# Cross attention interleaved with the next batch's self-attention front

## What was changed

Batch b's cross attention now runs beside batch b+1's front. The front is cut into 32 TensorE slots, one behind each half of a cross pair's scores, with tables that say in which pair VectorE and ScalarE do their part. Cross scores take banks 0 and 1, one half of the context for both units of a pair; the front takes banks 2 and 3. The last cross units, the sums and the output projection go into the next batch's middle. The first front and the last cross attention stand alone outside the loop. Self-attention's queries lie four heads to 128 rows (`q_s`), and a score matmul reads a head's 32 rows. The ring has four rows; rotary has its own buffer with one `rot_b`; the norms' root is taken on GpSimd instead of ScalarE; the last two context key groups stand in the middle; x2 is stored from SyncE's queue; `w_qkv` is loaded before `w_k`.

```diff
+OUT_FROM, V_FROM, V_SELF = 3, 11, 5
+N_NORM = N_COS + N_HYP
+NP = NU // 2
+NRING = 4
 ROOT_AT, LN_AT = 8, 13
 RECIP_AT = 15
+
+
+FRONT_PE = {0: [("turn_in", 0), ("turn_in", 1)],
+            **{2 + 2 * j + i: [("qkv", j, i)] for j in range(3 * NT) for i in range(2)},
+            **{14 + 2 * g + i: [("keys", g, i)] for g in range(4) for i in range(2)},
+            **{22 + g: [("turn_qk", g)] for g in range(3 * NT)},
+            **{28 + 2 * g + i: [("keys", 4 + g, i)] for g in range(2) for i in range(2)}}
+FRONT_DVE = {0: [("act_in", 0), ("act_in", 1)], 2: [("rotate", 0)], 3: [("rotate", 1)],
+             4: [("add_squares", 0)], 5: [("rotate", 2), ("add_squares", 1)], 6: [("rotate", 3), ("add_squares", 2)],
+             7: [("add_squares", 3), ("close_sums", 0)], 8: [("factors", 0)],
+             9: [("scale_qk", 0), ("scale_qk", 1)], 10: [("scale_qk", 2), ("scale_qk", 3)],
+             12: [("keys_turned", 0)], 13: [("keys_turned", 1)]}
+FRONT_ACT = {4: [("values", 0)], 7: [("values", 1)], 8: [("keys_out", 0)], 9: [("keys_out", 1)],
+             10: [("keys_out", 2)], 11: [("keys_out", 3), ("turned", 0)], 12: [("turned", 2)],
+             13: [("turned", 3)], 14: [("turned", 5)], 15: [("keys_out", 4)], 16: [("keys_out", 5)]}
...
-        q_m = sb("q_m", [P, H + N_HYP, S])
+        q_s = sb("q_s", [P, KC + 1, S])
         q_t = sb("q_t", [P, KC, S])
-        ring = sb("ring", [TT, 6, SC])
-        neg_s = ring[:, 0:3, :]
+        ring = sb("ring", [TT, NRING, SC])
+        flat = ring[:].rearrange("p i n -> p (i n)")
+        neg_s = flat[:, 0:3 * S].rearrange("p (i n) -> p i n", i=3)
+        prob = flat[:, 3 * S:6 * S].rearrange("p (i n) -> p i n", i=3)
...
+        rot = sb("rot", [TT, 3, D])
+        rot_a = rot[:, 0:2, :]
+        rot_b = rot[:, 2, :]
+        squares = rot[:, 0:2, N_SDPA * HD:D]
...
+            def turn_in(b, t):
+
+                pe.wait_ge(xn_ready.sem, xn_ready.at(b, t + 1))
+                for c in range(KC):
+                    mm = nc.tensor.transpose(bank[2 + t][:, c * TT:(c + 1) * TT], x_n[:, t, c * P:(c + 1) * P],
+                                             ident[0:TT, 0:TT])
+                mm.then_inc(in_tr.sem, 1)
+
+            def qkv(b, j, i):
+
+                t, part = j // 3, j % 3
+                if i == 0:
+                    pe.wait_ge(in_ready.sem, in_ready.at(b, min(j, 1) + 1))
+                    if j in (2, 3):
+                        pe.wait_ge(rot_parts.sem, rot_parts.at(b, j - 1))
+                    elif j == 4:
+                        pe.wait_ge(vs_ready.sem, vs_ready.at(b, 1))
+                    elif j == 5:
+                        pe.wait_ge(rot_parts.sem, rot_parts.at(b, 3))
+                for kc in (2 * i, 2 * i + 1):
+                    mm = nc.tensor.matmul(bank[2 + j % 2][0:TT, :], act_t[:, kc, t * TT:(t + 1) * TT],
+                                          w_qkv[:, kc, part * D:(part + 1) * D],
+                                          start=(kc == 0), stop=(kc == KC - 1))
+                if i == 1:
+                    mm.then_inc(qkv_done.sem, 1)
...
+            def turn_qk(b, g):
+
+                t, r = g // 3, g % 3
+                pe.wait_ge(qk_scaled.sem, qk_scaled.at(b, 2 * t + min(r, 1) + 1))
+                if g < 2:
+                    pe.wait_ge(k_ready.sem, k_ready.at(b, g + 3))
+                elif g == 3:
+                    pe.wait_ge(k_turned.sem, k_turned.at(b, 1))
+                else:
+                    pe.wait_ge(q_turned.sem, q_turned.at(b, {2: 1, 4: 2, 5: 3}[g]))
+                for c in range(KC if r < 2 else 2):
+                    src = qk[:, 2 * t + r, c * P:(c + 1) * P] if r < 2 else qk[:, 2 * t + c, D:D + P]
+                    mm = nc.tensor.transpose(bank[2 + g % 2][:, c * TT:(c + 1) * TT], src, ident[0:TT, 0:TT])
+                mm.then_inc(qk_tr.sem, 1)
+
+            def front(b, k):
+
+                for stage, *part in FRONT_PE.get(k, ()):
...
+            def hyp_scores(b, g):
+
+                t, hh = g // N_HYP, g % N_HYP
+                nk = (t + 1) * TT
+                if g >= N_HYP:
+                    pe.wait_ge(arg_ready.sem, arg_ready.at(b, g - N_HYP + 1))
+                for c in (KC - 1, KC):
+                    rows = head_rows_of(hh)
+                    mm = nc.tensor.matmul(bank[hh][0:TT, 0:nk], q_s[rows, c, t * TT:(t + 1) * TT],
+                                          keys_t[rows, c, 0:nk], start=(c == KC - 1), stop=(c == KC))
+                mm.then_inc(hyp_done.sem, 1)
...
+            def cross_out_step(prev, m):
+
+                t, kc = m // KC, m % KC
+                if kc == 0:
+                    pe.wait_ge(act_ready.sem, act_ready.at(prev, 2 * NT + t + 1))
+                project(bank[2 + t], w_o, t, kc)
...
+            def cross_scores(b, p, part):
+
+                if part == 1 or p >= 1:
+                    pe.wait_ge(cs_masked.sem, cs_masked.at(b, 2 * p + part))
+                for i in range(2):
+                    t, h = cross_unit(2 * p + i)
+                    rows = head_rows_of(h)
+                    mm = nc.tensor.matmul(bank[i][0:TT, 0:HC], q_t[rows, h // 4, t * TT:(t + 1) * TT],
+                                          k_t[rows, h // 4, part * HC:(part + 1) * HC], start=True, stop=True)
+                mm.then_inc(cs_done.sem, 1)
+
...
+            def middle(b, prev):
 
                 pe.wait_ge(q_turned.sem, q_turned.at(b, 2 * NT))
                 pe.wait_ge(k_turned.sem, k_turned.at(b, NT))
-                pe.wait_ge(k_ready.sem, k_ready.at(b, 2 * KC))
+                pe.wait_ge(k_ready.sem, k_ready.at(b, 6))
...
+                    hyp_scores(b, g)
+                    if prev is not None and g == 1:
+                        cross_weigh(prev, NP - 2)
+                    if prev is not None and g in (1, 3):
+                        cross_turn(prev, NU - 2 + g // 2)
+                if prev is not None:
+                    cross_weigh(prev, NP - 1)
+                    turn_sums()
+                    spread_sums(prev, 1)
...
+                        self_scores(b, u)
...
+                    if prev is not None and OUT_FROM <= u < OUT_FROM + NT * KC:
+                        cross_out_step(prev, u - OUT_FROM)
+                    if V_FROM <= u < V_FROM + V_SELF * KC:
+                        values_step(b, u - V_FROM, prev)
                     if u >= 4:
...
+                for g in (6, 7):
+                    for i in range(2):
+                        keys_group(b, g, i)
...
+            def cross(b, following):
 
                 for ready in q2_ready:
                     pe.wait_ge(ready.sem, ready.at(b, KC // 2))
-                for p in range(NU // 2 + 2):
-                    if p < NU // 2:
-                        cross_scores(p)
+                for p in range(NP + 1):
+                    if p >= 3:
+                        cross_weigh(b, p - 3)
                     if p >= 2:
-                        cross_weigh(p - 2)
...
+                        cross_turn(b, 2 * p - 4)
+                        cross_turn(b, 2 * p - 3)
+                    for part in range(2):
+                        if p < NP:
+                            cross_scores(b, p, part)
+                        if following is not None:
+                            front(following, 2 * p + part)
+
+            pe.wait_ge(w_k_in, 16)
+            pe.wait_ge(w_qkv_in, 16)
+            pe.wait_ge(pool_consts, 3)
+            for k in range(2 * NP):
+                front(0, k)
+            pe.wait_ge(weights_in, 16 * 4)
+            middle(0, None)
+            with pe.Fori(0, B - 1) as b:
+                cross(b, b + 1)
+                middle(b + 1, b)
+            cross(B - 1, None)
...
+            def rotate(b, r):
+
+                t, part = r // 2, r % 2
+                j = 3 * t + part
+                dve.wait_ge(qkv_done.sem, qkv_done.at(b, j + 1))
+                if r >= 1:
+                    dve.wait_ge(rot_ready.sem, rot_ready.at(b, r))
+                if r >= 2:
+                    dve.wait_ge(sq_used.sem, sq_used.at(b, r - 1))
...
+            def masked(b, p, part):
+
+                t = cross_unit(2 * p)[0]
+                n = 2 * p % NRING
+                cols = slice(part * HC, (part + 1) * HC)
+                dve.wait_ge(cs_done.sem, cs_done.at(b, 2 * p + part + 1))
+                if 2 * p >= NRING and part == 0:
+                    dve.wait_ge(cp_tr.sem, cp_tr.at(b, 2 * (2 * p + 2 - NRING)))
+                nc.vector.scalar_tensor_tensor(ring[:, n:n + 2, cols], ps_s[0][0:TT, :, 0:HC], 1.0 / SQRT_HD,
+                                               spread(mask[:, t, cols], 1, 2), ALU.mult, ALU.mult)\
+                    .then_inc(cs_masked.sem, 1)
+
+            def shifted(b, u):
+
+                t = cross_unit(u)[0]
+                dve.wait_ge(cs_masked.sem, cs_masked.at(b, u // 2 * 2 + 2))
+                dve.sem_inc(passed_dve, 1)
+                row = ring[:, u % NRING, :]
```

(218 more changed lines are left out.)

456 lines of the change are left out of this document (169 added, 287 removed).

## What the kernel has to compute

```python
def attn(x):                       # x is layernormed
    q, k, v = split(x @ qkv_w.T); q, k = rotary(q), rotary(k)
    sdpa(q[:6], k[:6], v[:6], 1 / sqrt(32))            # causal
    hyp_attn(q[6:10], k[6:10], v[6:10], curvature)     # causal
        # tq = sqrt(1/curv + sum(q*q)), tk alike; inner = q k^T - tq tk^T
        # arg = max(-curv * inner, 1 + 1e-7); scores = 1 / (1e-6 + sqrt(1/curv) * arccosh(arg))
    sdpa(q[10:] / |q|, k[10:] / |k|, v[10:], sqrt(32)) # causal
    return concat(...) @ proj_w.T + proj_b
def xattn(x, y, mask):             # x is layernormed, y the context
    q, k, v = x @ Wq + bq, y @ Wk + bk, y @ Wv + bv
    att = (q k^T / sqrt(32)) * mask - 1e10 * (1 - mask)
    return softmax(att) @ v @ Wo + bo
x = x + attn(layernorm(x)); x = x + xattn(layernorm(x), ctx, mask); x = x + ffn(layernorm(x))
```

## Where the time went without the edit

| | |
|---|---|
| median of 3 runs | 3437.75 us (3420.88 to 3438.28) |
| profiled execution, its own time | 3428.7 us |
| its span | 3426.9 us |
| TensorE (PE) busy in the span | 2838.6 us (83%) |
| VectorE (DVE) busy | 1985.9 us (58%) |
| ScalarE (ACT) busy | 1199.4 us (35%) |
| GpSimd (POOL) busy | 1114.2 us (33%) |

### Its profile

How to read it: one execution, slowest core, us unless ns; L and a number is a source line. 1 busy time by engine, 2 the same in 40 slices (tenths; PEclk the granted TensorE clock), 3 DMA queues, 4 the chain that set the end, 5 groups by cost and what they waited for, 6 DMA issues and landing times. The chain is left out here.

```text
span 3426.9 us, 41292 instructions
## 1 busy us (share of the span) xinstructions
PE 2838.6 (83%) x12584; PEld 1565.5 (46%) x12584; DVE 1985.9 (58%) x5674; ACT 1199.4 (35%) x3125; POOL 1114.2 (33%) x1100
## 2 busy tenths in 40 slices
PE   7899899898988998998989468778787878787766
PEld 4465555554654655555546234333333333333322
DVE  3564655545635646555456356667676767575654
ACT  2353344333523533443335113333232323232322
POOL 2102001011010020010110126466666666666665
PEclk9999999999999999999999679999998988998988
DMA  4000000000000000000000139798989898989998
GB/s 145 19 2 12 19 12 1 19 12 5 15 12 19 2 12 19 12 1 19 7 1 1 56 130 338 259 351 336 365 329 365 323 366 319 362 333 364 348 377 325
DMA packets 156974, 515.00 MB, mean 150 GB/s; under 512 B 16848, under 2 KB 27088, under 8 KB 156720
## 3 DMA queue, kind: packets, MB, share of 16 engines
q0 software_dynamic: 129024, 469.82, 36.4%
q1 hardware_dynamic: 24192, 36.95, 3.1%
q10 hardware_dynamic: 3504, 5.19, 0.5%
HBM read 504.56 MB, written 7.34 MB: 149 GB/s over the span
## 5 line engine op out<-in xcount | busy, mean ns | idle before, releaser
L1228 PE MATMUL e_ps_out<-e_rows,e_diag 128*128 128x512 f32 x1792 | 885.1, 644 | 276.1 <-issue 166.2
L1185 POOL DMA_INDIRECT e_rows<-in_experts,e_idx x896 | 903.2, 1008 | 473.1 <-issue 264.5
L1228 PEld LDWEIGHTS e_ps_out<-e_rows,e_diag 128*128 128x128 f32 x1792 | 361.6, 207 | 753.6 <-issue 648.1
L1346 DVE CUSTOM_DVE_ANT_0 e_rows<-e_rows,xn_all 128x512 f32<-128x512 f32 x896 | 568.3, 688 | 171.9 <-DMA e_rows<-in_experts,e_idx 129.9
L1408 ACT ACTIVATE e_diag<-ident_f,e_weight 128x128 f32<-128x128 f32 x896 | 286.3, 390 | 552.9 <-DVE e_weight L1357 225.9
L832 POOL TENSOR_TENSOR rstd<-var_eps,minus_half 112x2 f32<-112x2 f32 x16 | 11.5, 718 | 1162.7 <-DVE var_eps L518 1162.7
L689 DVE SCALAR_TENSOR_TENSOR ring<-ps_s,mask 112x750 f32<-112x750 f32 x256 | 239.9, 937 | 120.8 <-PE ps_s L447 120.8
L459 PE MATMUL ps_t<-ident,ring 112*125 112x112 f32 x1536 | 244.2, 298 | 32.9 <-ACT prob_t L796 32.9
L796 ACT COPY prob_t<-ps_t 125x336 f32<-125x336 f32 x512 | 199.9, 444 | 198.0 <-PE ps_t L459 198.0
L699 DVE CUSTOM_DVE_ANT_0 ring<-ring,mask_bias 112x750 f32<-112x750 f32 x256 | 241.0, 941 | 47.9 <-DVE ring L689 47.9
L788 ACT ACTIVATE ring<-ring,neg_max 112x750 f32<-112x750 f32 x256 | 237.3, 927 | 53.8 <-DVE neg_max L699 52.8
(11 more groups left out here) (159 smaller groups left out, 3262.9 us busy)
## 6 DMA issues: line engine op xcount, KB each, us to landing
e_rows<-in_experts,e_idx POOLq DMA_INDIRECT x896
ctx_t<-in_ctx_t SPq DMA_DIRECT2D x8, 1500.0 KB, 6.3
e_w_q<-in_ffn_wq SPq DMA_DIRECT2D x16, 256.0 KB
x_in<-in_x SPq DMA_DIRECT2D x8, 448.0 KB, 3.6
x_dram<-x ACTq DMA_DIRECT2D x8, 448.0 KB, 3.2
out<-acc SPq DMA_DIRECT2D x14, 256.0 KB
w_qkv<-in_w_qkv_t SPq DMA_DIRECT2D x1, 3072.0 KB, 21.2
acc<-x_dram SPq DMA_DIRECT2D x1, 3072.0 KB, 11.6
```

Of the source, the lines that this page charges most:

```text
L1185: pool.indirect_dma_start(rows[:, v % RING, k, :], None, table[:, :], bass.IndirectOffsetOnAxis(ap=idx[:, e:e + 1], axis=0))\
L1228: mm = nc.tensor.matmul(ps_out[t % 2][:], diag[:, HU * (v % ND) + k, :], rows[:, v % RING, k, D:], start=(s == 0 and k == 0), stop=(s == S ...
L1346: last = nc.vector.tensor_tensor_reduce(down, down, xn_all[:, t, :], 1.0, 0.0, ALU.mult, ALU.add, hidden[:, b, k:k + 1])
```

## A guess before measuring

TensorE was taken to bound the attention. Net 14 us in seven of eight batches, about 100 us, less about 25 us where parts run alone: 3438 - 75 = 3363 us, 8 in 10 between 3305 and 3425.

## On the chip

The kernel now needs 5.6% more time.

The changed kernel takes 3625.16 us (median of 10 runs, 3600.89 to 3660.04) against 3429.81 us before on the same chips: a ratio of 1.0558, 95% interval 1.0519 to 1.0597. It is slower, where 3305 to 3425 us was forecast. The profiled execution took 3639.1 us with a span of 3637.2 us. The load that opens the feed-forward layer starts at 2112.8 us of the span instead of 1912.7, so 200.1 of the span's 210.3 us were lost in the attentions.

A forecast was written before the change was run, and what follows sets the result against it.

The forecast's parts named there:

- the two ends: First front and last cross attention run alone: mask waits of 1 us times 16 pairs, larger weight first; about 25 us together.
- removes no matmul: Attention: the change can only fill TensorE's idle time, about 26.6 us a batch, and the slow stretches around it.
- the softmax sums: End of cross attention: their VectorE work now stands before self-attention's first shift; charged 2 us a batch.
- the sum of the saving: Per batch: filled waits for turned queries, hyperbolic and cross scores, output projection, slow stretch and smaller waits; 16 us.
- a slow stretch of about 4 us: Cross attention, after the 2.99 us wait for second-pair scores: slowness lasts a few groups; half counted as won back.
- The strongest rival that was named: Pairs: VectorE's work no longer fits or slots cannot hide masks; 2 us each, 224 us more, 3590 us; slower 0.07.
- The saving of 14 us a batch: Attention: 16 us filled less 2 us charged, net 14 us in seven of eight batches, about 100 us.
- The forecast mechanism: Lone cross attention: second half of a pair's scores waits for VectorE's mask of the first; 1 us times 16 pairs.

## Review

### Why the prediction was wrong

The forecast was 3363 us, 75 us less than the median of before that it started from; measured was 195 us more (3625.16 against 3429.81). The expected saving was 14 us in each of seven batches, less 25 us at the two ends. The trace splits the outcome. Up to the end of the last cross attention the changed kernel needs 2093.0 us of its span and the old one 1893.8. Of these 199 us, 135 lie in the seven sections from a cross attention's end to the next self-attention's end (what they take over 62.7 us each, their length with the full clock all through), 12 in the rest of the seven interleaved batches, 37 in the last cross attention and 15 in the first batch.

Two steps of the prediction failed. The larger: it put the cut of the score matmuls from 128 to 32 rows at nothing ("removes no matmul"), and charged 2 us a batch for the softmax sums that now stand ahead of self-attention. Their waits are near that charge, 0.94 and 1.76 us; what they set off, self-attention at half the clock, costs 21 to 25 us in six of seven batches. The other: the sum of the saving took each matmul at its old length, and a batch saves nothing.

**The main cause was not in the forecast: self-attention runs at half the clock.** The part from the end of cross attention to the end of self-attention takes 84 to 87 us in six of seven batches and 64.6 in one. The slow ones spend 48 to 59 us at 1.2 GHz, with TensorE busy nearly all the time (81.5 of 84.2 us in one). Two parts of the change make this together. The softmax sums of cross attention now stand ahead of self-attention and bring waits of 0.94 and 1.76 us, behind one of 2.88, and the clock falls, in five of seven batches behind the 0.94. And the scores now read a head's 32 rows instead of 128 padded ones. With the new order and scores that read 128 rows (each then sums four heads, which is not the layer's result) the kernel took 3494.4 us (ratio to before 1.0243), the sections 63.3 us: the clock fell at the same place and was back after 6.8 us instead of some 50. With 32-row scores and matmuls placed in the two shorter waits it took 3475.4 us (1.0173), six of seven sections 62.7 us, all at 2.4 GHz. Of the 65 us by which that run's attentions are still longer than before, 52 lie at the two ends. With nothing but the 32-row scores put into the old kernel it took 3548.5 us (1.0371), 17 us more in each batch, in the same stretch. So the unpadding costs more than the whole interleaving was to bring. At the full clock it buys nothing in self-attention's units, where two score instructions of 112 columns take 0.44 us on 32 rows and 0.45 on 128; it buys about 2 us in the hyperbolic scores (1.05 us against 3.19 for 16 in a row). Why the 32-row mix does not raise the clock stays open; the runs show only that it mostly does not.

The prediction had seen the clock at work: it counted on winning back half of a slow stretch of about 4 us at the start of cross attention. It took the clock as a debt that shrinks when waits are filled, and did not ask which new waits would stand in front of which matmuls. The page "TensorE: Matmul & The Clock Gate" of the Trainium skill, in its section "What's actually happening", has the clock set by how busy TensorE has been recently. The falls behind waits agree with that. The 46 us at 1.2 GHz without a gap in one section (1343 to 1389 us) do not agree with busy time as the trace counts it, and there the measurement decides.

**The strongest rival that was named did not happen.** It was that VectorE's masks and shifts no longer fit behind TensorE's work, at 2 us a pair. VectorE's masks and shifts fit behind the slots: with a projection or key slot in between, no score waited for a mask. Only the first pairs, whose slots are still empty, and the short slots that transpose queries and keys left waits of 0.60 to 1.04 us, 3.0 us in all in the batch of 236.0 us.

**The saving of 14 us a batch was zero.** Even the one batch whose self-attention soon won back the clock takes 236.0 us from cross attention's end to the next one's, against 235.5 before; with the waits filled five of six batches take 235.4 to 235.6. Idle time of TensorE fell from 24.8 to 19.5 us (235.51 - 210.71 and 236.02 - 216.52), 5.3, where some 16 were to be filled, most of them idle time (the items of that sum add up to 15.4): the waits for turned queries went, but 2.88 us for context keys, 1.66 for turned keys and 0.94 and 1.76 at the sums stand there now, and the 4 us between the turns of a pair stayed. And the busy time rose by 5.8 us, with 27 us at the low clock in both batches: the 48 instructions of the query-key-value projection take 25.0 us instead of 20.9 (1.4 of the 4.2 more in one slot at the low clock), the 128 of the cross scores 29.3 instead of 26.6. Here the sum failed by taking each part at its old length. That alternating makes them slower is shown for the cross scores: splitting the two halves of the scores in the old kernel, with no work added, lengthened a pair at the full clock from 4.76 to 5.12 us and, with a longer low stretch, the kernel by 2.4%. For the projection it is argued from that. The Trainium skill's page "TensorEngine Tiling (Array Packing)", section "Key Properties", says that changing the tiling mode drains TensorE. The 0.36 us without any wait fit it, though no run shows a drain as such.

**The ends cost twice what was charged.** Lone front and lone cross attention were put at 25 us. The first batch took 15.4 us more to the end of its self-attention (144.9 against 129.5), where the long low stretch also stands; with 128-row scores it took 134.7. The last cross attention took 36.9 us more (152.6 against 115.6). The forecast mechanism is there: 17 waits of about 1 us for VectorE's masks, 17.9 us in all, where the old kernel has one of 2.99. The rest is clock again: 61 us at the low level there, against 14 before; half of the difference, 24 us, is an estimate of what it costs. The mechanism was right, the size was not.

### What to carry to other kernels

Before a matmul is cut to the rows that it needs, look at the granted clock of its stretch: a matmul on fewer rows can take as many columns and leave the clock low that the padded one raised, and in the old kernel the padding was worth 17 us a batch. When work is moved, ask which wait now stands at the head of which stretch, and keep TensorE fed across that wait with other matmuls, even ones whose result nobody reads. And when two streams of matmuls are interleaved, take their lengths from a trace in which they alternate, not from one in which each runs in a row.

### What the runs showed of the hardware that was not expected

- The section with 32-row scores has two lasting speeds. Entered at 1.2 GHz it mostly stays there for some 50 us, though TensorE is busy without a gap for 46 of them; with its waits filled it stays at 2.4 GHz to its end (62.7 us at a clock of 1.00). In one batch of seven of the profiled run the same instructions left the low level after 6.8 us, behind the same waits of 0.94 and 1.76 us; what set that batch apart is not known.
- Three matmuls per batch that nobody reads, about 3 us of work, move the ratio to before from 1.0558 to 1.0173, about 130 us.
- At the full clock a score half of four 32-row instructions takes 0.89 us by itself, and two halves in a row 1.52. One more change to another shape and back cost 0.36 us a pair without any wait in the trace, in the kernel before.
- Cutting a score matmul from 128 rows to 32 gained no time at the full clock where it stands alone between other shapes: 0.45 and 0.44 us for two instructions of 112 columns, and the transpose behind them started 0.28 us after them with 128 rows and 0.38 with 32. In a row over four heads, 16 instructions of 224 columns took 1.05 us instead of 3.19.
